# Attention sums two steps at a time behind each visit's scores, with four sigmoid and six weight buffers

### Which function is being tuned?

```python
x = x + attn0(layernorm(x))       # x: (8, 4096, 1024) f32
x = x + ffn0(layernorm(x))
x = x + attn1(layernorm(x))
x = x + ffn1(layernorm(x))

def attn0(x):                     # 16 heads of 64, causal, no softmax
    Q, K, V = x_h * sign(bv_q), x_h * sign(bv_k), x_h * sign(bv_v)
    attn = where(causal, sigmoid(4 * (Q @ K.T) / 8), 0)
    return attn @ V
def ffn0(x):                      # int weights / 127, hidden size 3072
    return (silu(x @ wg.T) * (x @ wu.T)) @ wd.T
def attn1(x):                     # one head of 1024, band of 256, then a layer norm
    q, k, v = split(x @ W_qkv + b_qkv, 3)
    return layer_norm((band * (q @ k.T) / sqrt(1024 * 256)) @ v) * ln_w + ln_b
def ffn1(x):                      # ternary weights, 8-bit rounding of x per token
    return quantised(x) @ ternary.T * scale + bias
```

### What does the change do?

The sums of a visit (two steps) now stand behind the scores of the visit after it, in every visit. The dense chains that follow sums up to the next scores or transpose are narrow. There are four `at` buffers instead of six and six weight buffers instead of five. The scaled queries of the next unit (`qs`) are made one visit earlier. GpSimd adds `lnb` to a row when the first half of its value product is done, instead of right behind the normalisation. At the start, GpSimd issues the loads of the query and key weights one pair at a time between the statistics of the first rows, without waiting for all four row loads.

```diff
-ATS = 6
-GROUP = 1
-WRING = 5
+ATS = 4
+WRING = 6
@@ attention_visits
-    due = {}
-    for c in range(8):
-        for j in range(0, b + 1, GROUP):
-            group = range(c * (b + 1) + j, c * (b + 1) + min(j + GROUP, b + 1))
-            due[2 * group[-1] + 3] = group
-
-    def sums(group):
-        items = [("av", b, first + 4 * j + k) for j in group for k in range(4)]
-        if (group[-1] + 1) % (b + 1) == 0:
-            items.append(("oe", b, group[-1] // (b + 1)))
-        return items, 0.2 + 0.9 * len(group)
+    def sums(r):
+        c, p = divmod(2 * r, n)
+        items = [("av", b, first + 2 * r), ("av", b, first + 2 * r + 1)]
+        if p == n - 2:
+            items.append(("oe", b, c))
+        return items, 0.2 + 0.23 * (width(p) + width(p + 1))
 
     for r in range(4 * n):
...
-        if r in due:
-            items, time = sums(due[r])
...
-        if p == n - 2 and (c < 7 or 0 < b < LAST):
+        if p == max(n - 4, 2) and (c < 7 or 0 < b < LAST):
             items.append(("qs", b, c + 1) if c < 7 else ("qs", b + 1, 0))
...
         items += [("qk", b, g), ("qk", b, g + 1)]
         if r == 0 and b > 1:
             items.append(("ot", b - 1, 7))
+        if r:
+            behind_it, more = sums(r - 1)
+            items, time = items + behind_it, time + more
@@ order
-    seq = prep_items(0)[:4] + [("fa", 0, 0)] + prep_items(0)[4:]
+    seq = [(kind, 0, int(i)) for kind, i in (word.split(".") for word in """
+        xl.0 xl.1 xl.2 xl.3 pa.0 fa.0 pa.1 fa.1 pb.0 pa.2 fa.2 pb.1 pt.0 pa.3 fa.3 pb.2 pt.1 pb.3 fa.4
+        pt.2 fa.5 pt.3 ks.0
+    """.split())]
@@ Plan
         self.narrow, near = set(), False
-        for item in reversed(base):
+        for item in base:
             if item[0] == "av":
                 near = True
             elif item[0] == "qk" or item[0] in TURNED:
                 near = False
             elif near and item[0] in NARROW:
                 self.narrow.add(item)
@@ gpsimd_program
-        elif kind == "b2":
+        elif kind == "v" and i < 4:
             if b == 0 and i == 0:
                 e.wait_ge(G.ldr, 80)
+            wait_filled(e, G, item)
             e.wait_ge(G.xb, 8 * b + 4 + i + 1)
...
         elif kind == "fa":
-            for n in range(4):
-                e.wait_ge(G.xl[n], 16)
-            for n in range(4):
-                e.dma_start(out=G.wk_at[n], in_=G.wkt[n]).then_inc(G.al, 16)
-                e.dma_start(out=G.wq_at[n], in_=G.wqt[n]).then_inc(G.al, 16)
-            for n in range(4):
-                e.dma_start(out=G.x[1][:, n, :], in_=G.XIN[(4 + n) * 128:(5 + n) * 128, :]
-                            ).then_inc(G.x1l[n], 16)
+            if i < 4:
+                e.dma_start(out=G.wk_at[i], in_=G.wkt[i]).then_inc(G.al, 16)
+                e.dma_start(out=G.wq_at[i], in_=G.wqt[i]).then_inc(G.al, 16)
+            else:
+                for n in (2 * i - 8, 2 * i - 7):
+                    e.dma_start(out=G.x[1][:, n, :], in_=G.XIN[(4 + n) * 128:(5 + n) * 128, :]
+                                ).then_inc(G.x1l[n], 16)
```

More of the change, by code:

```diff
@@ L83, in attention_visits @@
             items.append(("ot", b - 1, 7))
+        if r:
+            behind_it, more = sums(r - 1)
+            items, time = items + behind_it, time + more
         out.append((time + 0.1 + 0.23 * both, 0.4 + 0.8 * both, items))
-    last = sums(due[4 * n + 1])[0] + ([("ot", b, 7)] if b in (0, LAST) else [])
+    last = sums(4 * n - 1)[0] + ([("ot", b, 7)] if b in (0, LAST) else [])
     return out + [(0.0, 0.0, [("ot", b, 6)] + last if n == 4 else last)]
```

### What did one profiled run look like?

The page is one execution under the profiler, slowest core; times in us unless marked ns, Lnnn a source line. Parts: engine busy times, 40 slices in busy tenths (PEclk is TensorE's granted clock), DMA queues, the critical chain, the costliest instruction groups (busy, mean ns, idle before and its releaser), DMA issues.

```text
span 2419.3 us, 49128 instructions; the slowest of 8 cores (2406.0 to 2419.3 us)
## 1 busy us (share of the span) xinstructions
PE 2209.1 (91%) x15318; PEld 994.5 (41%) x15318; DVE 1225.1 (51%) x2307; ACT 1238.0 (51%) x1517; POOL 310.4 (13%) x327
## 2 busy tenths in 40 slices
PE   4879989998999889998999989999999999889986
PEld 1434434445444434444434444444434344344443
DVE  5534557634683446635375353663335641438446
ACT  3223234334554356554666656777668777652012
POOL 3110122202120111102011020110110100201022
PEclk9889989999999999999999999999999999999998
DMA  9999877896467843476334763346843355523684
GB/s 182 181 177 175 262 184 158 178 274 201 115 171 217 263 153 113 131 236 226 115 120 153 227 222 118 114 126 196 254 149 102 117 175 185 170 75 122 208 269 159
DMA packets 143650, 421.60 MB, mean 174 GB/s; under 512 B 15600, under 2 KB 27888, under 8 KB 143088
## 3 DMA queue, kind: packets, MB, share of 16 engines
q1 hardware_dynamic: 130272, 364.98, 47.2%
q0 software_dynamic: 13136, 53.48, 13.7%
HBM read 410.01 MB, written 58.72 MB: 194 GB/s over the span
## 4 chain that ended last, share of the span: by engine, by line
PE 73%; DVE 9%; DMA 9%; issue 6%; ACT 2%; POOL 1%; DVEq 0%; SPq 0%; ACTq 0%; POOLq 0%
PE F L910 27%; PE F L912 17%; PE S L871 10%; PE O L887 9%; DMA w<-wb 3%; PE S L910 3%; DMA w<-wgu 3%; PE F L895 2%; ACT at L792 2%; DMA wb<-w 2%; DVE st L1130 1%; PE F L900 1%; PE F L1019 1%; DVE st L1131 1%; PE F L1010 1%
## 5 line engine op out<-in xcount | busy, mean ns | idle before, releaser
L792 ACT ACTIVATE at<-S 128x1024 bf16<-128x1024 f32 (+3 forms) x1152 | 1033.5, 951 | 751.8 <-PE S L871 750.7
L910 PE MATMUL F<-fq,w 128*128 128x512 bf16 x1864 | 441.7, 383 | 10.7 <-DMA w<-wgu 5.5
L871 PE MATMUL S<-qh,kv 64*128 64x512 bf16 (+1 forms) x2240 | 332.2, 368 | 17.4 <-ACT at L792 10.8
L728 POOL TENSOR_TENSOR rs<-ve,half 128x1 f32<-128x1 f32 x160 | 103.4, 647 | 1619.7 <-DVE ve L1135 1612.1
L887 PE MATMUL O<-at,kv 128*64 128x512 bf16 (+1 forms) x2240 | 278.4, 368 | 10.0 <-DVE at L1265 8.3
L910 PEld LDWEIGHTS F<-fq,w 128*128 128x128 bf16 x1864 | 171.1, 98 | 249.4 <-issue 69.7
L1355 DVE SCALAR_TENSOR_TENSOR sg<-F,sg 128x512 f32<-128x512 f32 x175 | 120.8, 690 | 278.7 <-ACT sg L823 274.3
L912 PE MATMUL F<-fq,w 128*64 128x512 bf16 x1840 | 226.9, 388 | 17.8 <-DMA w<-wgu 16.8
L910 PE MATMUL F<-w,h 128*128 128x512 bf16 x932 | 221.2, 380 | 7.8 <-DMA w<-wb 5.3
L823 ACT ACTIVATE sg<-F 128x512 f32<-128x512 f32 x175 | 104.9, 599 | 168.3 <-PE F L910 116.3
L871 PEld LDWEIGHTS S<-qh,kv 64*128 64x128 bf16 x2240 | 78.5, 94 | 250.4 <-issue 239.6
(11 more groups left out here) (187 smaller groups left out, 2192.7 us busy)
## 6 DMA issues: line engine op xcount, KB each, us to landing
w<-wb SPq DMA_DIRECT2D x400, 512.0 KB, 4.5
kv<-kvd SPq DMA_DIRECT2D x280, 256.0 KB, 3.4
w<-wgu POOLq DMA_DIRECT2D x60, 512.0 KB, 10.1
w<-ad SPq DMA_DIRECT2D x36, 512.0 KB, 4.3
XOUT<-x SPq DMA_DIRECT2D x32, 512.0 KB, 5.1
x<-XIN SPq DMA_DIRECT2D x28, 512.0 KB, 7.4
wb<-w SPq DMA_DIRECT2D x28, 512.0 KB, 7.1
wb<-wd POOLq DMA_DIRECT2D x12, 512.0 KB, 44.1
```

The costliest lines, as they stand in the source:

```text
L728: e.tensor_tensor(out=G.rs[J % JOBS][:], in0=G.ve[J % JOBS][:], in1=G.half[:], op=ALU.pow).then_inc(G.lp, 1)
L792: a.activation(out=G.at[g % ATS][:, :, 0:n], in_=G.S[g % 2][:, :, 0:n], func=AF.Sigmoid, scale=0.5).then_inc(G.sa, 1)
L871: mm = t.matmul(G.S[g % 2][:, h, 0:512 - q0], keys[r, p % 4 * 128:p % 4 * 128 + 128], Q[r, q0:512], start=True, stop=True)
L910: return t.matmul(out, fixed, moving, start=start, stop=stop)
```

### What were the times without the change?

| what | value |
|---|---|
| time, median of 3 runs | 2428.62 us |
| profiled execution, its own time | 2420.86 us |
| its span on the slowest core | 2419.3 us |
| TensorE matmuls busy | 2209.1 us (91%) |
| ScalarE busy; VectorE busy | 1238.0 us; 1225.1 us |
| TensorE busy from 0 to 360 us | 274.9 us |
| TensorE busy from 360 to 2100 us | 1660.9 us |
| TensorE busy from 2100 to 2420 us | 273.4 us |
| ScalarE busy from 1800 to 2100 us | 222.96 us of 300 |
| TensorE's waits for weights (`w`), summed | about 43 us |

### What happened to the run time?

Slower: a run takes 0.77% more time than it did.

The changed kernel takes 2459.67 us (median of 20 executions), the kernel before 2430.89 us beside it. The ratio is 1.0077, with a 95% interval of 1.0047 to 1.0107: it is slower by 0.8%, and outside the predicted range. In some executions the cores of one die were granted a lower clock and took longer; the ratios leave these out (the medians without them are 2449.6 us after and 2428.6 us before), and beside the ratios only profiled executions, or cores, without it are compared. The profiled executions' own times are 2420.86 us before and 2435.81 us after.

A forecast was written before the change was run, and what follows sets the result against it. Behind the start TensorE was taken to bound the kernel: 2428.6 - 15 (sigmoid wait) + 20 (narrow chains) - 12 (weights) - 5 (start, addition) + 5 (new waits) = about 2421 us; predicted 2418 us, range 2385 to 2445.

The forecast's parts named there:

- The new waits for masks and for the drained sums: Sums on TensorE: new waits for masks and for the drained sums may cost 5 us.
- The prediction's strongest way to a slower end: Narrow pairs 20 ns dearer (60 us), first sums' eviction waits in 64 units (19 us): 2487 us; over 2% slower: 0.09.
- The changes of array shape: Borders between scores, sums and chains on TensorE: four per two visits before and after, no gain.
- Narrow chains: Some 3,000 wide products become narrow, 0.247 us a pair against 0.237: 27 us at most, 20 counted as cost.
- An even order of sums: Two sums per visit take away most of a 0.19 us sigmoid wait; 120 pairs in the last two blocks, 15 us saved.
- The sixth weight buffer and what goes with it: TensorE's 43 us of waits for weights: 12 us saved; the start, short of DMA throughput, gains nothing from the buffer.
- The earlier start and the later addition: Earlier start of the loads and later GpSimd addition may give 5 us.
- The two other misses: The terms for the sigmoid wait (15 us saved) and for narrow chains (20 us lost).

### Why was the prediction wrong?

The main cause of the slower time: with sums in every visit, one visit behind their scores, TensorE reaches the diagonal steps' sums before VectorE has made their masks, or the next unit's sums before VectorE has drained the one bank of `O`. The changed kernel's sums waited 40.2 us for VectorE against 9.9 us before. With the masks left out of both, the changed kernel (2393.85 us) was no longer slower than the same kernel with the old order of sums (2397.31 us); with masks it was 21.3 us slower (2435.81 against 2414.51 us). In blocks 4 to 7 the loss of 29.1 us against the old order shrank to 3.4 us.

- The new waits for masks and for the drained sums were named and priced at 5 us in all. **This term failed.** The waits alone rose by 30 us: those for masks from 8.3 to 30.1 us, those for `O` from 1.6 to 10.1 us. VectorE takes its work in the order of its list, and at the start of block 7 the statistics of two rows stood ahead of the masks: one wait of 3.54 us, behind which TensorE ran at half the clock (granted 0.50) for the next 3.4 us. The prediction's strongest way to a slower end had the drain of `O` in it, but as 64 equal waits of 0.3 us (19 us), where 17 waits came to 10.1 us; the masks' 19 waits, the larger part, were not in it. The Trainium skill, "PSUM — Partial Sum Buffer", section "Engine vs sequencer instructions", says that VectorE's queue is strict first in, first out; the trace agrees, as these masks start only when the statistics are done (1832.26 us).
- The changes of array shape were forecast to stay at four per two visits, without gain. The order of the work bears that out: scores to sums and narrow chains to scores in each visit. One more border in each visit was tried, with every chain wide: sums took 0.56 us until the chain started instead of 0.45 us, so a border costs 0.1 us, and the kernel came out at a ratio of 1.0128 to the kernel before instead of 1.0077 (the intervals overlap). The Trainium skill, "TensorEngine Tiling (Array Packing)", section "Key Properties", says that a change of the tiling mode drains TensorE; the trace shows the 0.1 us at the border, not the drain itself.
- Narrow chains were to cost 20 us, as a narrow pair was read as 10 ns dearer than a wide product. That was mis-sized: a pair took 0.238 us after, a wide product 0.237 us before, and eight products took 1.83 us in either shape. So the 0.247 us per pair, a mean over the places where pairs stood before, was no price of the shape.
- An even order of sums was to take 15 us of waits for sigmoids away. The prediction read 0.19 us of wait from one visit, where the scores behind eight matmuls of sums took 0.73 us to the next start, and counted it for 120 pairs of visits. **This step failed as well:** the visit was an exception. In blocks 4 to 7 of the kernel before, about 150 such places have a median of 0.54 us, the same as scores behind a chain, and 17 of them took over 0.65 us. There was little to take away, and TensorE's waits of scores for ScalarE rose from 14.3 to 22.6 us.
- The sixth weight buffer and what goes with it were to save 12 us. The waits for weights fell by that much, from 43 to 29.5 us; that the buffer did it is not shown, as no run changed it alone, and the scores' waits for their queries rose from 7.4 to 15.4 us.
- The earlier start and the later addition were to give 5 us. The first scores came 9.6 us earlier (21.43 against 31.05 us), but those of block 1 waited 12.7 us for their queries, which waited 11.3 us for the first load of keys, and block 4 started as early as before. Still, the change without its order of sums and its buffers took 2414.64 us, 0.8% less than the kernel before by the ratio, and 6.3 us less by the profiled executions. How that splits between the start and the addition was not tried; in its trace block 4 started 2.5 us later than before and blocks 4 to 7 took 6.5 us less, which does not speak for the start.

The two other misses, 15 us saved and 20 us lost, nearly cancel in the sum, which is luck; the range failed because the waits of the sums rose by six times the price in the sum. That two other orders by pairs don't help was shown too: with the sums two visits behind their scores, the waits for masks fell to 1.2 us and those for the drain rose to 34.8 us, and with the pairs two visits behind and ahead of the scores the sums waited 41.9 us for the drain.

### What carries over to other kernels?

When work is moved closer behind what it depends on, price the new waits by the list of the engine that stands between, at its worst place (here the two rows' statistics ahead of the masks), not by the mean length of the one instruction. Count the visits between the last use and the next first use of a buffer that exists once: here the single bank of `O` had two in the old order, and the three orders by pairs with narrow chains that left it one paid 36 to 49 us of waits of the sums for VectorE. One visit is not too short by itself: with the masks out of VectorE's list no wait of the changed kernel's sums for VectorE was left, so it is what stands ahead of the drain that has to be priced. A pair of kernels that leaves the suspected work out of both orders separates such waits from everything else that a reordering moves.

### What did the runs show of the hardware that was not expected?

- A wait of 3.54 us on TensorE was followed by 3.4 us at a granted clock of 0.50, which is 1.2 GHz, so that eight narrow pairs took 3.22 instead of 1.83 us. Part of a wait's price is booked as busy time behind it.
- The scaling of the queries (`qh`, 128x512 bf16 on VectorE) takes 0.35 us as a rule; where it began 0.5 us into GpSimd's addition of `lnb` (1817.49 to 1819.85 us) it took 2.00 us and ended 0.15 us after it (the kernel before has two of 2.44 us, each begun 0.5 us into such an addition):

```profile
1817.49 2.36 POOL L748 TENSOR_TENSOR x<-x,c_lnb 128x1024 f32<-128x1024 f32 x1 [0.46 <-PE F L910]
...
1818.00 2.00 DVE L1256 TENSOR_SCALAR qh<-kv,c_bvq 128x512 bf16<-128x512 bf16 x1
```

- Halving the columns of a matmul and running the two halves side by side cost nothing measurable: 0.238 us a pair against 0.237 us.
